# Moving the scan's projections into the layer-0 attention, and splitting the rope attention's value products into column halves

### What does this kernel compute?

```
# L0 attention: q = ctx Wq, k = ctx Wk; softmax(q k^T) applied to layernorm(x); gated residual
# L1 attention: 32 heads of 16 columns, rotary positions on q and k
q, k, v = xn @ Wq, ctx @ Wk, ctx @ Wv        # rope on q and k
x = x + gate * (softmax(q k^T / 4) v @ Wout + bout)
# L3 mixer, its projections (they read only the context)
u  = silu(causal_conv4(ctx @ in_proj.T) + conv_b)      # 512 channels
dt, B, C = split(u @ x_proj.T)                          # 16 + 16 + 16
dt = softplus(dt @ dt_proj.T + dt_b);  A = -exp(A_log)
# the selective scan itself runs beside the layer-2 attention and reads u, dt, B, C from DRAM
```

### What was edited?

The stage l3_project goes away; its work is issued inside l0_xattn, batch by batch, with PSUM banks 6 and 7 as a ring of its own ("side"). In l1_xattn the value group of each key tile is issued as two groups of 256 query columns, one behind each of the next two score pairs; the v products of the last eight token tiles are issued late, four before the last head transposes and four among the first maxima; ScalarE takes all copies of the transposed x; the clears of the key buffers go from VectorE to GpSimd, and of v only the columns of ones are set; the places of the output products and residuals in the order move a little. The diff, cut:

```diff
+        side = Ring(sem, "l3p", (6, 7), jobs + [(f"spare{k}", None) for k in range(len(jobs) % 2)])
...
+                project_x(b)
                 for m in range(ST):
-                    ring.wait_for(pe, i, free=f"e{m}", drained=["q", "k"])
+                    ring.wait_for(pe, b, free=f"e{m}", drained=["q", "k"])
                     ring.fill(product(pe, bank(f"e{m}"), [(qt[:, m * P:(m + 1) * P], kt[:])]))
-                pe.wait_ge(probs_ready, (i + 1) * ST)
+                project_dt(b, 0)
+                project_dt(b, 1)
+                project_in(b + 1, 0)
+                project_dt(b, 2)
+                pe.wait_ge(probs_ready, (b + 1) * ST)
                 for n in range(ST):
-                    ring.wait_for(pe, i, free=f"pt{n}")
+                    ring.wait_for(pe, b, free=f"pt{n}")
                     ring.fill(transpose_group(pe, bank(f"pt{n}"), [probs[:, m, n * P:(n + 1) * P] for m in range(ST)],
                                               g["ident"][:]))
-                for l in range(ST):
-                    ring.wait_for(pe, i, free=f"out{l}", drained=["pt2", "pt3"])
-                    ring.fill(product(pe, bank(f"out{l}"), [(xt[:, n, l * P:(l + 1) * P], probs_t[:, n, :])
-                                                            for n in range(ST)]))
+                project_in(b + 1, 1)
+                project_dt(b, 3)
+                output(b, 0)
+                project_in(b + 1, 2)
+                output(b, 1)
+                project_in(b + 1, 3)
+                output(b, 2)
+                output(b, 3)
...
+                signs(b, 0)
+                signs(b, 1)
+                pad(b + 1, 0)
+                signs(b, 2)
                 for n in (0, 2):
-                    ring.wait_filled(act, i, f"pt{n}")
+                    ring.wait_filled(act, b, f"pt{n}")
                     copy(act, "act", ring, f"pt{n}", probs_t[:, n, :], bank(f"pt{n}"))
+                pad(b + 1, 1)
+                signs(b, 3)
+                small_exp(b)
+                pad(b + 1, 2)
+                logarithm(b)
+                pad(b + 1, 3)
+                inverse(b)
+                squares(b)
+                gated(b + 1)
...
+                for k in range(1, len(ATANH)):
+                    if k > 1:
+                        horner_st.wait(dve)
+                    horner_st.inc(dve.scalar_tensor_tensor(
+                        poly, poly if k > 1 else q, ATANH[k] / ATANH[0], q if k < len(ATANH) - 1 else r,
+                        ALU.add, ALU.mult))
+                horner_st.wait(dve)
+                dve.scalar_tensor_tensor(dt[:, b % 2, c, :], poly, ATANH[0], relu[:, b % 2, c, :],
+                                         ALU.mult, ALU.add).then_inc(dt_ready, 1)
...
+                convolve(b + 1, 0)
...
+                convolve(b + 1, 1)
+                convolve(b + 1, 2)
+                convolve(b + 1, 3)
+                for t in range(ST):
+                    residual(dve, ring, b, f"out{t}", g, b * ST + t, g["gate"][:, 0:1])
+                    softplus(b, t)
...
-                jobs += [(f"xt{t // ST}_{c}", "act" if c % 2 else "dve") for c in range(DC)]
+                jobs += [(f"xt{t // ST}_{c}", "act") for c in range(DC)]
             if t >= LAG:
                 jobs += turn_jobs(t - LAG)
-            jobs += [(f"{n}{t}", "act") for n in "kvq"]
+            jobs += [(f"{n}{t}", "act") for n in ("kvq" if t < LATE_V else "kq")]
         for t in range(TILES - LAG, TILES):
             jobs += turn_jobs(t)
-        front = Ring(sem, "l1a", range(8), jobs + [(f"spare{k}", None) for k in range(-len(jobs) % 8)])
+        front = Ring(sem, "l1a", range(7), jobs + [(f"spare{k}", None) for k in range(-len(jobs) % 7)])
...
+            def late_v(t):
+                project(f"v{t}", ctx_t[:, t // ST % 2], wkv, D, t % ST, small)
...
-            def value_jobs(gg, kt):
-
+            def value_jobs(gg, kt, half):
+
+                cols = slice(half * (S // 2), (half + 1) * (S // 2))
                 main.wait_for(pe, 0, drained=[f"p{gg}_{kt}_{PAIRS - 1}_1"])
-                if kt == 0:
+                if kt == 0 and half == 0:
                     outr.wait_for(pe, 0, free=f"o{gg}")
                 for j in range(HG):
                     h = gg % NG * HG + j
-                    last = pe.matmul(bank(f"o{gg}", outr)[32 * j:32 * j + 32, :],
+                    last = pe.matmul(bank(f"o{gg}", outr)[32 * j:32 * j + 32, cols],
                                      v[:, gg // NG, kt, h * VW:h * VW + 2 * HD],
-                                     probs[:, kt % 2, j, :], start=(kt == 0), stop=(kt == ST - 1),
-                                     tile_position=(0, 32 * j))
-                if kt == ST - 1:
+                                     probs[:, kt % 2, j, cols], start=(kt == 0 and half == 0),
+                                     stop=(kt == ST - 1 and half == 1), tile_position=(0, 32 * j))
+                if kt == ST - 1 and half == 1:
                     outr.fill(last)
...
-            for k in range(SETS):
-                for lo in (2 * HD, HALF + 2 * HD):
-                    dve.memset(ks[k][lo:lo + 32].bitcast(F32), 1.0).then_inc(ones_done, 1)
-            dve.memset(v[:], 1.0).then_inc(ones_done, 1)
-            for ring in (front, main, small):
+            heads = v[:].rearrange("p b s n -> p (b s) n")
+            dve.memset(heads[:, :, 0:H1 * VW].rearrange("p t (h w) -> p t h w", w=VW)[:, :, :, HD:VW], 1.0
+                       ).then_inc(ones_done, 1)
+            dve.memset(heads[:, :, H1 * VW:], 1.0).then_inc(ones_done, 1)
+            for ring in (main, small):
                 ring.credit(dve, "dve")
             ln.credit(dve)
             st = Steps(q_steps, TILES * ROPE_STEPS)
             st.begin(0)
             for t in range(TILES):
                 b, s = t // ST, t % ST
-                if s == 0:
-                    if b > 0:
-                        front.wait_filled(dve, 0, f"q{t - 1}")
-                    for c in range(0, DC, 2):
-                        front.wait_filled(dve, 0, f"xt{b}_{c}")
-                        copy(dve, "dve", front, f"xt{b}_{c}", xt[:, c, :], bank(f"xt{b}_{c}", front))
-                    if b + 1 < NB:
-                        ln.vector(dve, b, b + 1, lambda: front.wait_filled(dve, 0, f"xt{b}_3"))
+                if s == 0 and b + 1 < NB:
+                    ln.vector(dve, b, b + 1, lambda: front.wait_filled(dve, 0, f"xt{b}_3"))
                 front.wait_for(dve, 0, drained=[f"q{t}"])
...
+            for k in range(SETS):
+                for lo in (2 * HD, HALF + 2 * HD):
+                    pool.memset(ks[k][lo:lo + 32].bitcast(F32), 1.0).then_inc(ones_done, 1)
+            pool.wait_ge(ones_done, 2 * SETS + 2)
...
+LATE_V = 2 * ST
+LATE_PLACES = (5, 8, 11, 13)
...
-    order = [("m", n) for n in range(LEAD)]
+            for c, (gr, kt, place) in enumerate(out_places):
+                side.setdefault((first + l + gr, kt, place), []).append(("o", b, l, c))
+            side.setdefault((first + l + 2, 2, "m0"), []).append(("x", b, l))
+    order = []
+    for n in range(LEAD):
+        order.append(("m", n))
+        if n in LATE_PLACES:
+            order.append(("w", LATE_V + ST + LATE_PLACES.index(n)))
     for gg in range(GROUPS):
         for kt in range(ST):
             n = (gg * ST + kt) * PAIRS + LEAD
+            last = (gg, kt - 1) if kt else (gg - 1, ST - 1)
             for j in range(PAIRS):
                 order.append(("s", gg, kt, j))
+                order += side.get((gg, kt, f"s{j}"), [])
+                if j == 1 and last[0] >= 0:
+                    order.append(("v", *last, 1))
                 if n + j < N_MAX:
                     order.append(("m", n + j))
-                order += side.get((gg, kt, j), [])
-            if (gg, kt) > (0, 0):
-                order.append(("v", gg, kt - 1) if kt else ("v", gg - 1, ST - 1))
+                order += side.get((gg, kt, f"m{j}"), [])
+                if j == 0 and last[0] >= 0:
+                    order.append(("v", *last, 0))
             if kt == 2 and gg > 0:
                 order.append(("t", gg - 1))
-    return order + [("v", GROUPS - 1, ST - 1), ("t", GROUPS - 1)]
+    return order + [("v", GROUPS - 1, ST - 1, half) for half in range(2)] + [("t", GROUPS - 1)]
...
-PHASES = [l0_xattn, l0_ffn, l1_xattn, l1_ffn, l3_project, l2_xattn, l2_ffn, l3_gate, l3_ffn]
+PHASES = [l0_xattn, l0_ffn, l1_xattn, l1_ffn, l2_xattn, l2_ffn, l3_gate, l3_ffn]
```

More of the change, by code:

```diff
@@ L330, in l0_xattn @@
         neg_max, total, inv = sb("neg_max", [P, ST]), sb("total", [P, ST]), sb("inv", [P, ST])
+        a_neg, skip = g["a_neg"], g["skip"]
+        xd_dram, u_dram, dt_dram = g["xd_dram"], g["u_dram"], g["dt_dram"]
+        w_in_proj = sb("w_in_proj", [P, CC, D])
+        w_x, w_dt = sb("w_x", [P, DC, XD]), sb("w_dt", [RANK, D])
+        conv_w, conv_b = sb("conv_w", [P, DC, TAPS]), sb("conv_b", [P, DC])
```

(183 more changed lines are left out.)

249 lines of the change are left out of this document (65 added, 184 removed).

### What does the profiler show before the change?

How to read it: one execution, slowest core, us unless ns; L and a number is a source line. 1 busy time by engine, 2 the same in 40 slices (tenths; PEclk the granted TensorE clock), 3 DMA queues, 4 the chain that set the end, 5 groups by cost and what they waited for, 6 DMA issues and landing times. The chain is left out here.

```text
span 4110.3 us, 41041 instructions
## 1 busy us (share of the span) xinstructions
PE 3403.2 (83%) x13540; PEld 1959.4 (48%) x13540; DVE 2798.3 (68%) x3897; ACT 1549.6 (38%) x2482; POOL 1166.4 (28%) x870
## 2 busy tenths in 40 slices
PE   6787877888778853799999999999999699999616
PEld 3475532333355521444444455445444388877513
DVE  4347867777489855578777877787777733246578
ACT  1232335555444426234344333333333311136300
POOL 0100750000000002355544545454545313412100
PEclk9788979999999975899999999999999869999858
DMA  1244432222540001333433444344333442347511
GB/s 64 72 141 166 117 107 57 57 57 49 124 58 1 1 32 69 133 126 127 132 124 122 126 130 131 124 125 130 129 116 108 125 88 75 108 164 250 212 51 41
DMA packets 240557, 428.08 MB, mean 104 GB/s; under 512 B 40031, under 2 KB 73439, under 8 KB 233712
## 3 DMA queue, kind: packets, MB, share of 16 engines
q1 hardware_dynamic: 234128, 408.89, 33.2%
q0 software_dynamic: 6240, 16.81, 1.1%
HBM read 347.68 MB, written 81.59 MB: 104 GB/s over the span
## 5 line engine op out<-in xcount | busy, mean ns | idle before, releaser
L2037 POOL TENSOR_TENSOR l2x_inflow<-l2x_dtu,l2x_rows_b 128x512 f32<-128x512 f32 x256 | 406.6, 1591 | 536.5 <-DVE l2x_state L1916 395.4
L179 POOL TENSOR_TENSOR ln_work<-ln_work,minus_half 128x4 f32<-128x4 f32 x33 | 33.4, 1013 | 1374.8 <-DVE ln_work L167 1374.8
L1916 DVE TENSOR_TENSOR_SCAN l2x_state<-l2x_decay,l2x_inflow 128x512 f32<-128x512 f32 x256 | 378.1, 1477 | 27.3 <-ACT l2x_decay L1782 18.2
L1002 DVE TENSOR_REDUCE l1x_mx<-psum 128x2 f32<-128x1024 f32 x256 | 311.8, 1223 | 100.6 <-PE psum L846 99.0
L1739 ACT ACTIVATE l2x_probs<-psum,l2x_soft,l2x_norms 128x512 f32<-128x512 f32 x256 | 195.8, 775 | 460.9 <-DVE l2x_soft L1842 460.9
L955 ACT ACTIVATE l1x_split<-psum 128x1024 f32<-128x1024 f32 x256 | 251.6, 1023 | 176.6 <-PE psum L846 176.6
L126 PE MATMUL psum<-l2x_xt,l2x_wq 128*128 128x512 f32 x512 | 246.3, 627 | 1.9 <-issue 0.2
L126 PE MATMUL psum<-l2x_probs_t,l2x_v_tok 128*128 128x512 f32 x512 | 235.2, 602 | 13.2 <-DVE l2x_probs_t L212 9.9
L126 PE MATMUL psum<-l2x_kt,l2x_qt 128*128 128x512 f32 x512 | 243.4, 620 | 0.0
L1925 DVE TENSOR_TENSOR l2x_state<-l2x_state,l2x_rows_c 128x512 f32<-128x512 f32 x256 | 222.7, 870 | 27.4 <-DMA l2x_rows_c<-l3x_xd_dram 21.9
L1782 ACT ACTIVATE l2x_decay<-l2x_dt,a_neg 128x512 f32<-128x512 f32 x256 | 181.0, 720 | 125.4 <-DVE l2x_state L1916 125.4
(11 more groups left out here) (386 smaller groups left out, 7397.0 us busy)
## 6 DMA issues: line engine op xcount, KB each, us to landing
l2x_rows_b<-l3x_xd_dram SPq DMA_DIRECT2D x256, 256.0 KB, 3.6
l2x_rows_c<-l3x_xd_dram SPq DMA_DIRECT2D x256, 256.0 KB, 3.7
l1x_heads_dram<-l1x_stage SPq DMA_DIRECT2D x32, 512.0 KB, 4.1
l2x_wq<-l_wq SPq DMA_DIRECT2D x16, 1024.0 KB, 7.9
l2x_wo<-l_wo SPq DMA_DIRECT2D x16, 1024.0 KB, 5.2
l2f_xs_dram<-l1f_empty SPq DMA_DIRECT2D x1, 11799.0 KB
l2r_xs<-l2f_xs_dram SPq DMA_DIRECT2D x23, 513.0 KB, 3.8
l2r_raw<-l_w SPq DMA_DIRECT2D x11, 1024.0 KB, 7.2
```

Of the source, the lines that this page charges most:

```text
L1002: main.drain(dve.tensor_reduce(mx[:, gg % 2, :, j, t], g["psum"][:, b:b + 2, :], AX.X, ALU.max), f"m{n}_0", banks=2)
L1916: dve.tensor_tensor_scan(state[:, s % KEPT, :], decay[:, s % 3, :], inflow[:, s % 3, :], 0.0, ALU.mult, ALU.add).then_inc(scan_done, 1)
L2037: pool.tensor_tensor(inflow[:, s % 3, :], dtu[:], rows_b[:, s % 3, :], ALU.mult).then_inc(inflow_ready, 1)
```

### How fast was the old version?

| | before |
|---|---|
| median of 3 launches | 4101.42 us (4093.51 to 4103.92) |
| the profiled execution: time, span | 4112.03 us, 4110.3 us |
| TensorE busy, share of the span | 3403.2 us, 83% |
| VectorE busy | 2798.3 us, 68% |
| ScalarE busy | 1549.6 us, 38% |
| GpSimd busy | 1166.4 us, 28% |
| granted TensorE clock, mean | 0.907 |

### What happened to the run time?

Faster: a run takes 3.5% less time than it did.

The changed kernel takes 3958.35 us (median of 4, 3946.95 to 3964.96) where the kernel before takes 4102.47 us: a ratio of 0.9646, 95% interval 0.963 to 0.9662, so 144 us less. The profiled execution has a span of 3960.9 us.

A forecast was written before the change was run, and what follows sets the result against it. The prediction took three stages, where the change acts, to wait on chains rather than on one full engine. Its terms, merge, front stage and main loop, summed as 4101 - 114 - 18 - 36 = 3933 us, between 3893 and 3978.

The forecast's parts named there:

- the merge: Layer-0 attention and scan projections: the 195 us projection stage disappears, the attention grows by 81 us, net -114 us.
- the limit of the merged stage: Merged layer-0 attention: VectorE becomes the limit, with 66 + 107 = 173 us of work.
- The forecast of 218 us for the stage: Merged layer-0 attention: VectorE's 173 us of work plus idle and waiting time, about 218 us, so +81.
- 32 and 10 of waits: Merged stage: score-softmax chain idles VectorE about 8 us in each of four batches; loads and ScalarE's logarithm chain about 10.
- The front part of the rope attention: Rope attention's front stage: clears and xt copies leave VectorE, the last eight v products leave the stage, -18 us.
- The main loop: the term that was mis-sized: Rope attention's main loop: half a value group fits into TensorE's 0.75 us wait, -0.28 us x 128 = -36 us.
- The cost of the halves: Rope attention's main loop: some 10 us allowed for twice as many short matmuls, within the -36 us.
- the next floor: Rope attention's main loop: VectorE's 362.71 us over 128 tiles, 2.83 each, is the next floor.
- The way to end slower: Merged attention serialises fully and a half value group costs as much as a whole: 4124 us; chance of slower 0.02.

### Why was the prediction right, and which terms were off?

- **Direction and size.** The forecast was 3933 us, within 3893 to 3978; the kernel takes 3958 us, 144 us less than before where 168 us less was forecast. The cause of most of it is the one named: the scan's projections, 194.5 us as a stage of their own, now run inside the layer-0 attention, which grew by only 88.5 us. With that merge alone undone the kernel took 4054.8 us, so the merge is worth 96.5 of the 144 us; 114 had been forecast.
- **Why the merge pays.** It was forecast that VectorE would be the limit of the merged stage. It is busy 174.7 of 226 us there; apart, the two stages had it busy 172.9 of 326.6 us. The work is the same and 102 us of its idle time went. Leaving out 21.9 us of VectorE's work in the merged stage shortened the stage by 16.7 us, so VectorE's instruction stream does set most of the pace. It isn't alone: TensorE is busy 172.2 us there, and its same matmul records took 188.2 us with the stages apart, when the projections ran at a granted clock of 0.66; what the clock gave wasn't tried by itself. The forecast of 218 us for the stage (its terms, 173 of work, 32 and 10 of waits, add up to 215) was 8 us short. VectorE is idle 51 us where 42 had been allowed: this is the list of its longest waits in the merged stage.

```profile
DVE l0x_conv L572 <- ACT l0x_padded L212: 15.5, 4, 8.3
DVE l0x_neg_max L605 <- PE psum L126: 13.9, 16, 5.4
DVE l0x_small L589 <- ACT l0x_magnitude L521: 4.5, 1, 4.5
DVE xn L172 <- PE psum L126: 3.7, 3, 1.2
```

- **The front part of the rope attention.** It was forecast that clears and copies taken off VectorE, and eight v products taken out of the part, save 18 us; measured -24.0 us. TensorE's four waits for VectorE's copies of the transposed x, 18.2 us before, are gone, and the granted clock is 0.95 where it was 0.89. Four of the v products now stand among the first maxima, and that stretch grew by 3.9 us. The parts of this term weren't tried apart.
- **The main loop: the term that was mis-sized.** Forecast -36 us: half a value group fits into TensorE's wait for the exponentials, 0.28 us for each of 128 key tiles. Measured -22.9 us in the loop, and 6.4 us of that is not the order's: the kernel before ran its first head group (four key tiles) at a granted clock of 0.50, and with the loop's whole order undone, at a granted clock of 1.00, the loop took 459.4 us, not 465.8. That kernel took 3982.8 us, 24.5 more than the changed one, and its loop 16.5 us more. The mechanism is right: the wait fell from 67.4 to 0.8 us, and a steady key tile went from 3.28 to 3.01 us, 0.27 us less and so close to the forecast. The step that failed is to take it 128 times. The wait had stood in only 89 places. With all else equal (output products at their old places), halves shortened a head group without output products from 13.5 to 12.3 us, and one with them, 12 of the 32, from 15.9 to 15.8 us: there the output products already filled part of the wait, and what was left of it, about 1.4 us, went into the cost of the halves. Over the whole loop the halves were worth 19.2 us in that comparison.
- **The cost of the halves and the floor.** A half group holds TensorE for 0.57 us at the least where a whole one held it for 0.99 us, so two cost 0.15 us more. About 10 us had been allowed for the loop; the value groups went from 140.7 to 164.2 us, and TensorE's busy time in the loop from 394.0 to 425.3 us. The forecast named VectorE, 2.83 us for a key tile, as the next floor. TensorE, busy 3.08 us for a key tile already before, comes first, and it is now busy 425.3 of 443 us; its waits for VectorE's maxima are 4.7 us in all. (The 2.83 counts the stretch of the first maxima too; in the loop alone VectorE was busy 346.3 us, 2.71 for a key tile.) Nothing in the forecast's sum hung on that floor.
- **Was the split needed?** As far as it was tried. One group of 512 columns behind the second score pair gave TensorE 24.6 us less work and a loop 19.4 us longer, about 8 us of which is a lower granted clock in its first two head groups; TensorE waited 49 us for VectorE's maxima instead. Behind the second maximum pair it waited 78.9 us for ScalarE's exponentials. These kernels took 3974.5 and 3998.5 us.
- **The new places of the output products add nothing once the halves are in.** With the halves kept and the old places put back the kernel took 3958.7 us. With whole groups, the new places cost 16 us. With the halves in TensorE waits for almost nothing, so there is no wait for its side work to fill or to miss.
- **The way to end slower didn't come.** It needed a merged stage that fully serialises (+195 us, measured +88.5) and a half group that costs as much as a whole one (0.99 us, measured 0.57). The Trainium skill, page "TensorE: Matmul & The Clock Gate", section "Back-to-back issue gap", has 262 cycles from one isolated matmul to the next for 256 columns at full clock and 518 for 512, about half; these groups, of eight matmuls with 32-column weights, show 0.57 to 0.99, that is 58%.

### What carries over to other kernels?

Two stages are worth merging when their work is independent and the engine that will set the pace of the merged stage stands idle about half of each (here VectorE, busy 66 of 138 and 107 of 195 us). The merged stage was as long as that engine's work plus the waits that its queue still met (here 175 + 51 us). Where a large indivisible group holds back a chain, splitting it can remove the wait, but price the pieces from the trace, and count in how many places the wait stands before you multiply: here 89 of 128, and where other work already filled part of the wait the split gained almost nothing. Compare the sum with the occupancy of the engine that runs the pieces, too. Places of side work matter only as long as that engine waits somewhere, so read its list of waits first.

### What did the hardware show?

VectorE's instructions with two SBUF inputs stretched when GpSimd multiplied at the same time. In the merged stage there are 64 such steps of the polynomial (128 x 512, two inputs). The 52 that don't meet GpSimd's product take 0.68 to 0.69 us, the 12 that do take 1.01 to 1.65 us; this is the line of half of them (durations in ns, min/median/max), and the moment at which two steps take 3.31 us.

```profile
L589 DVE SCALAR_TENSOR_TENSOR l0x_small<-l0x_small,l0x_magnitude x32: 692/692/1646, 84.4 to 244.7; 128x512 f32<-128x512 f32 x32
```

```profile
80.85 6.31 POOL L639 TENSOR_TENSOR l0x_ratio<-l0x_ratio,l0x_small 128x512 f32<-128x512 f32 x4 [9.65 <-ACT l0x_ratio L516]
...
84.39 3.31 DVE L589 SCALAR_TENSOR_TENSOR l0x_small<-l0x_small,l0x_magnitude 128x512 f32<-128x512 f32 x2
```

The Trainium skill, page "SBUF — State Buffer", section "SBUF: two separate sides", describes the pair of ports that VectorE and GpSimd share as an exclusive lock held for a whole instruction; the stretch from 0.69 to 1.65 us here agrees, as each of GpSimd's products takes 1.27 to 1.73 us.

The granted clock differs between executions of the same instructions: the layer-0 attention without the projections, 320 matmul records both times, took 137.8 us at 0.90 and 133.0 us at 0.94. The start of the rope attention's main loop did the same: its first head group, 66 records, took 18.7 us at 0.50 and 14.0 us at 0.89.
